# Two graph layers on one core: the attribute terms of the scores move to the setup, and the last stores of the first convolution to GpSimd

**Trace summary.** The page is one execution under the profiler, slowest core; times in us unless marked ns, Lnnn a source line. Parts: engine busy times, 40 slices in busy tenths (PEclk is TensorE's granted clock), DMA queues, the critical chain, the costliest instruction groups (busy, mean ns, idle before and its releaser), DMA issues. The chain is left out here.

```text
span 8333.6 us, 151283 instructions
## 1 busy us (share of the span) xinstructions
PE 3924.0 (47%) x47300; PEld 3210.4 (39%) x47300; DVE 6378.9 (77%) x10212; ACT 1124.6 (13%) x1254; POOL 5520.6 (66%) x5188
## 2 busy tenths in 40 slices
PE   5555766666677000387866576400033333333331
PEld 4544544565566000265656566400022222222221
DVE  8698999999999998199999999999424444444442
ACT  0000000000000676000000000277301111111110
POOL 0377777788777000577778877777337777777776
PEclk9999965677555555555577655555555555555555
DMA  1265444455257776242245326799413333333332
GB/s 53 50 184 148 127 115 115 139 175 156 74 159 232 268 276 232 32 109 51 47 129 156 100 46 197 234 324 324 158 39 79 79 79 79 78 79 79 78 79 55
DMA packets 580247, 1086.07 MB, mean 130 GB/s; under 512 B 176366, under 2 KB 281364, under 8 KB 580170
## 3 DMA queue, kind: packets, MB, share of 16 engines
q1 hardware_dynamic: 298986, 699.06, 25.8%
q0 software_dynamic: 168864, 186.13, 12.5%
q10 hardware_dynamic: 112320, 200.03, 6.6%
HBM read 689.72 MB, written 394.99 MB: 130 GB/s over the span
## 5 line engine op out<-in xcount | busy, mean ns | idle before, releaser
L550 POOL DMA_INDIRECT got<-table,src_i x3232 | 3686.3, 1141 | 985.2 <-issue 985.2
L1462 POOL DMA_INDIRECT e_got<-b_table,e_index x1616 | 1526.3, 945 | 499.4 <-issue 401.5
L1499 DVE TENSOR_TENSOR e_pre<-e_a,e_got 128x256 f32<-128x256 f32 x404 | 174.2, 431 | 1098.1 <-DMA e_got<-b_table,e_index 1080.1
L1545 PE MATMUL e_tp<-ident,e_pre 128*128 128x128 f32 x808 | 277.4, 447 | 1143.6 <-DVE e_pre L1499 1143.6
L949 PE MATMUL fp<-pp,x_t 128*128 128x98 bf16 x9696 | 610.0, 237 | 343.5 <-DVE x_t L912 343.5
L949 PEld LDWEIGHTS fp<-pp,x_t 128*128 128x128 bf16 x9696 | 576.2, 116 | 377.3 <-issue 377.2
L1253 DVE TENSOR_TENSOR_SCAN s_run<-s_same,msg 128x1552 f32<-128x1552 bf16 x202 | 684.1, 3387 | 7.0
L1217 ACT ACTIVATE acc<-s_run 128x1552 f32<-128x1552 f32 x202 | 602.2, 2981 | 325.1 <-DVE s_run L1253 325.1
L1545 PEld LDWEIGHTS e_tp<-ident,e_pre 128*128 128x128 f32 x808 | 117.1, 204 | 1218.2 <-issue 654.1
L1110 PE MATMUL segps<-ident,last 128*97 128x128 f32 x2 | 1.0, 500 | 1206.0 <-PEq L130 1206.0
L868 PE MATMUL gp<-g_val,g_lo 128*128 128x49 bf16 x9696 | 564.3, 214 | 0.0
(11 more groups left out here) (262 smaller groups left out, 8492.1 us busy)
## 6 DMA issues: line engine op xcount, KB each, us to landing
rows<-acc SPq DMA_DIRECT2D x202, 776.0 KB, 3.9
s_back<-flow SPq DMA_DIRECT2D x202, 528.0 KB, 4.9
x_los<-lo_rows SPq DMA_DIRECT2D x202, 512.0 KB, 3.8
x_losi<-lo_rows SPq DMA_DIRECT2D x202, 512.0 KB, 4.7
flow<-got ACTq DMA_DIRECT2D x174, 528.0 KB
got<-table,src_i POOLq DMA_INDIRECT x3232
row_starts<-zero ACTq DMA_DIRECT2D x202, 256.0 KB
s_att<-in_edge_attr SPq DMA_DIRECT2D x202, 256.0 KB, 5.1
```

Source lines behind the costliest of these rows:

```text
L550: pool.indirect_dma_start(got[:, r, t], None, table, bass.IndirectOffsetOnAxis(ap=src_i[:, b * BT + t:b * BT + t + 1], axis=0)).then_inc(g ...
L1462: pool.indirect_dma_start(got[:, u, t], None, b_table, bass.IndirectOffsetOnAxis(ap=index[:, u, t:t + 1], axis=0)).then_inc(gathered[u], 16)
L1545: last = pe.transpose(tp[u % 2][:, t // 2 * P:(t // 2 + 1) * P], pre[:, u, t:t + 2].rearrange("p t f -> p (t f)"), ident[:, :])
```

**Timings so far.**

| what | number |
| --- | --- |
| time, median of three runs | 8350.24 us |
| profiled execution, and its span | 8335.39 us, 8333.6 us |
| mean granted TensorE clock | 0.606 |
| VectorE busy | 6378.9 us, 77% of the span |
| GpSimd busy | 5520.6 us, 66% |
| TensorE busy | 3924.0 us, 47% |
| ScalarE busy | 1124.6 us, 13% |
| first layer norm (end of the setup) begins | 278.29 us |
| 0 to 290 us: VectorE busy, granted clock | 238.40 us, 1.00 |
| 900 to 2650 us: VectorE busy, granted clock | 1706.87 us, 0.64 |
| last store of gathered rows in the first convolution is issued | 2701.33 us |
| first ScalarE instruction of `messages` in the first convolution | 2716.50 us |
| 2750 to 3300 us: VectorE busy, DMA share | 526.58 us, 0.78 |
| 5400 to 5900 us: VectorE busy, DMA share | 478.57 us, 0.94 |
| float32 matmul with 128 moving columns in the last layer, mean | 447 ns |

**Computes.**

```python
def _kgconv(x, src, dst, e, W, b, ai_w, ai_b, aj_w, aj_b, ew_w, ew_b):
    x = x @ W.T + b
    x_i = x[dst]
    x_j = x[src]
    alpha = x_i @ ai_w.T + ai_b + (x_j @ aj_w.T + aj_b) + (e @ ew_w.T + ew_b)
    alpha = jax.nn.leaky_relu(alpha, NEG_SLOPE)
    m = jax.ops.segment_max(alpha, src, num_segments=N_NODES)
    ex = jnp.exp(alpha - m[src])
    s = jax.ops.segment_sum(ex, src, num_segments=N_NODES)
    alpha = ex / (s[src] + 1e-16)
    msg = alpha * (x_j + e)
    out = jax.ops.segment_sum(msg, dst, num_segments=N_NODES)
    return jax.nn.relu(out)
...
e = r @ rel_w.T + rel_b
x = _kgconv(feat, src, dst, e, c1_lin_w, ...)
x = jax.nn.relu(x)
x = _kgconv(x, src, dst, e, c2_lin_w, ...)
```

**Modification.** The attributes are also laid out feature by feature on the host, as 128 rows (four quarters of the edges, 32 features each) of 51,712 edges. In the setup TensorE multiplies each span of 512 columns by a matrix of both weight vectors, which gives eight rows; ScalarE copies them from PSUM and stores them to `term_rows`, and at the setup's end `z[0]` and `z[1]` are loaded from there. ScalarE issues the loads and the stores. `leaders` and `peaks` lose their attribute work. `KEPT_EARLY` becomes (18, 18) and `EXP_AFTER` (16, 12); the clearing of `row_starts` is split between the convolutions.

```diff
-KEPT_EARLY = (NBATCH // RING, NBATCH // RING * 3 // 4)
-EXP_AFTER = (NBATCH // RING * 3 // 4, NBATCH // RING // 2)
+QUARTERS = P // R
+SPAN = P * BT // QUARTERS
+TURNS = NBATCH // RING
+FIRST_TURNS = (TURNS + 1) // 2
+KEPT_EARLY = (TURNS * 3 // 4, TURNS * 18 // 25)
+EXP_AFTER = (TURNS * 16 // 25, TURNS * 12 // 25)
...
+                    for r in range(RING):
+                        sp.wait_ge(terms_out[r], 16 * ((NBATCH - 1 - r) // RING + 2))
+                    for k in range(2):
+                        sp.dma_start(z[k][:, :], term_rows[k * QUARTERS:(k + 1) * QUARTERS, :].rearrange("q m -> (q m)")
+                                     .rearrange("(p t) -> p t", p=P)).then_inc(terms_back, 16)
+                    sp.wait_ge(terms_back, 32)
+
+                @block.scalar
+                def _(act):
+                    for r in range(RING):
+                        act.sem_inc(terms_out[r], 16)
+                    act.sem_inc(terms_copied, 2)
+
+                    def load(b, r):
+                        act.dma_start(attr_in[:, r], attr_t[:, bass.ds(b * SPAN, SPAN)]).then_inc(attr_loaded[r], 16)
+
+                    def copy(b, r, turn):
+                        act.wait_ge(terms_ready, b + 1)
+                        act.wait_ge(terms_out[r], 16 * turn)
+                        act.activation(terms[:, r], terms_p[r % 2][0:2 * QUARTERS, :], ACT.Copy).then_inc(terms_copied, 1)
+                        act.wait_ge(terms_copied, b + 3)
+                        act.dma_start(term_rows[:, bass.ds(b * SPAN, SPAN)], terms[:, r]).then_inc(terms_out[r], 16)
+
+                    for b in range(RING + 1):
+                        if b:
+                            copy(b - 1, b - 1, 1)
+                        load(b, b % RING)
+                    with act.Fori(0, TURNS - 1) as i:
+                        for u in range(1, RING + 1):
+                            copy(i * RING + (u + RING - 1), (u - 1) % RING, i + 2)
+                            load(i * RING + (u + RING), u % RING)
+                    for b in range(NBATCH - 1, NBATCH):
+                        copy(b, b % RING, b // RING + 1)
...
+                    def attr_terms(b, r, turn):
+                        pe.wait_ge(attr_loaded[r], 16 * turn)
+                        pe.wait_ge(terms_copied, b + 1)
+                        pe.matmul(terms_p[r % 2][0:2 * QUARTERS, :], v_q[:, :, :].rearrange("p k q -> p (k q)"),
+                                  attr_in[:, r], start=True, stop=True).then_inc(terms_ready, 1)
...
-                    accumulate(pe, add_batch)
+                    over_batches(pe, attr_terms, 0, FIRST_TURNS)
+                    add_batch(0, 0, start=True)
+                    with pe.Fori(0, TURNS // 2) as i:
+                        for u in range(1, 2 * RING + 1):
+                            add_batch(i * (2 * RING) + u, u % RING)
+                            if u % 2 == 0:
+                                attr_terms((i + FIRST_TURNS) * RING + u // 2, u // 2 % RING, i + (FIRST_TURNS + u // 2 // RING + 1))
+                    for b in range(NBATCH - RING, NBATCH):
+                        add_batch(b, b % RING, stop=b == NBATCH - 1)
...
-                        dve.tensor_tensor(prod[:, r % 2], att[:, r], mid(v[:, 0, 1:R + 1], [P, BT, R]), ALU.mult)\
-                           .then_inc(prod_ready, 1)
-                        maxima(b, r)
-                        dve.wait_ge(prod_ready, b + (RING + 1))
-                        dve.tensor_reduce(z[0][:, bass.ds(b * BT, BT)], prod[:, r % 2], AX.X, ALU.add).then_inc(terms, 1)
...
-                    def edge_terms(b, r, turn):
-                        dve.wait_ge(att_in[r], turn * 16)
-                        dve.wait_ge(terms, b + 1)
-                        dve.tensor_tensor(prod[:, :, :], att[:, r], mid(v[:, 1, 1:R + 1], [P, BT, R]), ALU.mult)\
-                           .then_inc(prod_ready, 1)
-                        dve.wait_ge(prod_ready, b + (RING + 1))
-                        dve.tensor_reduce(znext[:, bass.ds(b * BT, BT)], prod[:, :, :], AX.X, ALU.add).then_inc(terms, 1)
...
```

More of the change, by code:

```diff
@@ L48 @@
 RING = 4
-KEPT_EARLY = (NBATCH // RING, NBATCH // RING * 3 // 4)
-EXP_AFTER = (NBATCH // RING * 3 // 4, NBATCH // RING // 2)
 assert NBATCH % RING == 1
+QUARTERS = P // R
+SPAN = P * BT // QUARTERS
+TURNS = NBATCH // RING
+FIRST_TURNS = (TURNS + 1) // 2
+assert TURNS % 2 == 1
+KEPT_EARLY = (TURNS * 3 // 4, TURNS * 18 // 25)
+EXP_AFTER = (TURNS * 16 // 25, TURNS * 12 // 25)
+assert TURNS - KEPT_EARLY[0] <= EXP_AFTER[1]
 FW = D + 2
@@ L109, in gnn_kernel @@
                c2_w, c2_b, c2_ai_w, c2_ai_b, c2_aj_w, c2_aj_b, c2_ew_w, c2_ew_b,
-               w1, b1, w2, b2, src_t, out):
+               w1, b1, w2, b2, src_t, attr_t, out):
     ctx = ExitStack()
@@ L165, in gnn_kernel @@
         const_rows = dram("const_rows", [8, BT * P], BF16)
+        term_rows = dram("term_rows", [2 * QUARTERS, EP // QUARTERS], F32)
         src_i = sb("src_i", [P, W], I32)
@@ L231, in gnn_kernel @@
             hist = pb("hist", [P, NB], F32, c)
+            rel_q = sb("rel_q", [D, QUARTERS, R], F32, c)
+            v_q = sb("v_q", [P, 2, QUARTERS], F32, c)
+            attr_in = sb("attr_in", [P, RING, SPAN], F32, c)
+            terms = sb("terms", [2 * QUARTERS, RING, SPAN], F32, c)
+            terms_p = [pb(f"terms_p{j}", [P, SPAN], F32, c) for j in range(2)]
+            v_ready, terms_ready, terms_copied, terms_back = (sem(f"t_{n}") for n in ("v", "re", "co", "ba"))
+            attr_loaded = [sem(f"t_lo{r}") for r in range(RING)]
+            terms_out = [sem(f"t_ou{r}") for r in range(RING)]
             edges_in, small_in, made = sem("edges_in"), sem("small_in"), sem("made")
@@ L251, in _ @@
                     sp.dma_start(ew[:, 1:2], c2_ew_w.rearrange("a d -> d a")).then_inc(small_in, 16)
+                    for q in range(QUARTERS):
+                        sp.dma_start(rel_q[:, q], rel_w).then_inc(small_in, 16)
                     for k, b in enumerate((c1_ai_b, c1_aj_b, c1_ew_b, c2_ai_b, c2_aj_b, c2_ew_b)):
@@ L305, in _ @@
                     then(dve.tensor_scalar(below[:, :], iota[:, :], lane[:, 0:1], None, ALU.is_gt))
+                    then(dve.memset(v_q[:, :, :], 0.0))
+                    dve.wait_ge(proj_done, 2)
+                    for q in range(QUARTERS):
+                        own = slice(q * R, (q + 1) * R)
+                        dve.tensor_copy(v_q[own, :, q], small[own, 448:450]).then_inc(v_ready, 1)
                     dve.wait_ge(edges_in, 80)
-                    dve.wait_ge(small_in, 16 * 11)
+                    dve.wait_ge(small_in, 16 * (11 + QUARTERS))
                     then(dve.tensor_scalar(tmp_i[:, :], dst_i[:, :], P - 1, None, ALU.bitwise_and))
@@ L384, in _ @@
                 def _(pe):
-                    pe.wait_ge(small_in, 16 * 11)
+                    pe.wait_ge(small_in, 16 * (11 + QUARTERS))
                     pe.wait_ge(chain, 7)
@@ L391, in _ @@
                     last.then_inc(proj_done, 1)
+                    pe.matmul(small[:, 448:450], rel_q[:, :, :].rearrange("d q r -> d (q r)"), ew[:, :], start=True, stop=True)
                     pe.transpose(small[0:R + 1, 128:128 + D], rel_aug[:, :], ident[0:D, 0:D]).then_inc(proj_done, 1)
                     pe.sem_inc(hot_used, 2)
+                    pe.wait_ge(v_ready, QUARTERS)
+                    def attr_terms(b, r, turn):
[3 more added lines that the diff above has]
+                                  attr_in[:, r], start=True, stop=True).then_inc(terms_ready, 1)
                     def add_batch(b, r, start=False, stop=False):
@@ L565, in store, with keep_first, keep_second @@
                 act.dma_start(wide[:, bass.ds(b * BT, BT), :], got[:, r]).then_inc(kept[r], 16)
-                if clear:
+                if clear is not None:
                     for half in range(2):
-                        act.dma_start(blank[:, bass.ds(b * BT + half * HB, HB), :],
+                        act.dma_start(blank[:, bass.ds((b + clear) * BT + half * HB, HB), :],
                                       zero[:, :].rearrange("p (t f) -> p t f", f=D)).then_inc(cleared, 16)
-            over_batches(act, store, begin, end)
+            if clear and begin == 0:
+                act.wait_ge(gathered[0], 16 * BT)
+                act.dma_start(wide[:, 0:BT, :], got[:, 0]).then_inc(kept[0], 16)
+                with act.Fori(begin, end) as i:
+                    for u in range(1, RING + 1):
+                        store(i * RING + u, u % RING, i + (u // RING + 1))
+            else:
+                over_batches(act, store, begin, end)
+        def keep_first(act, got, gathered, kept, begin, end):
+            keep(act, got, gathered, kept, begin, end, 0)
+        def keep_second(act, got, gathered, kept, begin, end):
+            rest = TURNS - KEPT_EARLY[0]
+            if begin == 0:
+                keep(act, got, gathered, kept, 0, rest, KEPT_EARLY[0] * RING)
+                begin = rest
```

(45 more changed lines are left out.)

**Forecast.** The prediction took VectorE to bound the first convolution and a serial ring the setup: about 235 us gained against a setup about 295 us longer, net 60 us slower, 8,410 us, range 8,325 to 8,500.

**Outcome.** New time over old: 1.0149, so slower.

The changed kernel took 8476.7 us, median of four runs (8468.71 to 8479.16), beside 8351.22 us for the kernel before: a ratio of 1.0149, 95% interval 1.0131 to 1.0166. It is slower by about 125 us, twice the 60 us forecast; the time lies in the stated range.

A forecast was written before the change was run, and what follows sets the result against it.

The forecast's parts named there:

- this ring: Setup: each span's load, matmul, copy and next load run in sequence without prefetch, 5.3 us a span, 101 times, 535 us.
- the setup's growth at 295 us: Setup: with 101 spans and the reload of both vectors it ends near 575 us instead of 278 us.
- 0.9 us at full clock: Setup, a span's matmul on TensorE: four times a 128-column matmul's 447 ns, halved.
- the other terms: Setup, per span: load 2.3 us plus 0.8 us for 256 KB, copy 0.65 us, issues and semaphores 0.7 us.
- 327 us off VectorE: First convolution: products, sums and attribute waits beside the lane maxima and the peaks disappear, together 327 us.
- 70 to 110 us back at the Exp: First convolution: VectorE waits this long because ScalarE must store batch 64 before the Exp.
- counted 235 us: First convolution: the gain left of 327 us after VectorE's wait at the Exp, about 235 us.
- somewhat later: First convolution: batch 64's store, at 1,827.7 us before, would go out later once the stage ahead shrinks; no size given.
- 26.2 us of waiting for attributes: First convolution, beside the lane maxima: VectorE's wait for attributes, 26.2 us, counted among the 327 us removed.
- The rest held: After the Exp: messages overlap the last gathers and stay bound by VectorE; the second convolution hardly moves.

**Why the prediction was right in its direction and too small.**

**The main cause.** The change is slower because its setup runs load, matmul, copy and next load one after another, 101 times: 5.84 us each, and the setup ends at 633.7 us instead of 278.3 us. With the loads issued four spans ahead and nothing else altered, the setup ended at 384.4 us and the kernel took 0.9848 of the time before instead of 1.0149. The forecast named this ring as the cost, and that held. With the count batches moved forward between the spans, VectorE's wait of 242.7 us for the first of them shrank to at most 8.5 us and the time didn't move (ratio 1.0149): that wait was a symptom.

**The setup: one term mis-sized.** The forecast put a span at 5.3 us and the setup's growth at 295 us; they were 5.84 us and 355 us. These 60 us are nearly all of the miss of 65 us (60 us forecast, 125 us measured). The step that failed is the matmul, put at "0.9 us at full clock". It took 1.87 us, 98 us more over 101 spans, of which the other terms gave some 50 us back; with the matmul done twice, a span became 1.62 us longer on the mean, so it does stand in the ring. The other terms came out a little under the forecast, which had taken only 2.3 us of the load from a row and estimated the rest: the load 2.74 us (3.1 forecast), the copy to the store's issue 0.61 (0.65), the issues 0.56 (0.7).

"Full clock" is what failed in that term. The trace of the kernel before gives a granted clock of 1.00 for its first 290 us, and this case shows that such a row is no evidence of the speed of a matmul (below): all 202 matmul instructions of the changed kernel's spans took 1014 to 1061 ns, two to a span, and a span's matmul took the same 1.87 us where another run's granted clock was 0.50. With the loads ahead, while spans followed each other every 1.7 us, the same matmul took 1.02 us.

The working behind 0.9 us had an error besides. It took the mean of 447 ns of a matmul with 128 columns four times, 1.79 us, and halved that. Before the halving this is near the 1.87 us measured, but by luck, for the 447 ns are one instruction, and a span's matmul is two:

```profile
L1577 PE MATMUL e_tp<-ident,e_pre 128*128 128x128 f32 x808 | 277.3, 447 | 1161.9 <-DVE e_pre L1531 1161.9
...
L455 PE MATMUL terms_p<-attr_in,v_q x202: 1014/1040/1061, 30.4 to 618.6; 128*8 128x512 f32 x101
```

The first row is 808 transposes in 808 instructions, the second 101 spans in 202. One instruction of 512 columns took 1.04 us and not 1.79 us, and two of them, overlapping, 1.87 us: one error hid the other.

The Trainium skill, "TensorE: Matmul & The Clock Gate", section "What's actually happening", says that the array's default state is the throttled one and activity releases it. The two durations of the same matmul, 1.87 us in the sparse ring (TensorE busy 97.88 of 308 us) and 1.02 us in the dense stretch of the run with the loads ahead (14.27 of 25 us), agree. The second part of the changed kernel's setup doesn't bear it out: TensorE was busy 254.42 of 289 us there, and the matmul still took 1.87 us. What released the faster speed stays open.

**The convolution: the gain was right, and its parts were not.** The forecast took 327 us off VectorE, the attribute work beside the lane maxima and beside the peaks. It gave 70 to 110 us back at the Exp, the exponential of the scores, which ScalarE runs only after the stores set ahead of it, the last of them batch 64's, and counted 235 us. Measured: 121.6 and 149.5 us shorter in the two stages, 271 us, and 37 us longer at the Exp, which leaves 234 us. The 327 us were 56 us too much, and the wait was shorter for it: VectorE came later to an Exp whose time the store sets. That mechanism held. The Exp ran 1570.4 us after the start of the first layer norm, 235 us sooner than in the kernel before (1805.6 us). The gain up to the Exp thus hangs on the store of batch 64 alone, which went out 1567.2 us after that start and before the change 1549.4 us; the forecast had put it "somewhat later" without working the 18 us out, and that they fitted is luck.

Two errors are in the 327 us.

- Means of single instructions were added, but neighbours overlap on VectorE. Beside the lane maxima a batch's product and sum have means of 732 and 727 ns, 1.46 us. The products started 3.46 us apart, and after the change a batch's two reductions follow in 2.29 us (six in 6.87 us), so the pair was worth 1.17 us, 118 us for 101 batches and not 147. Two products before, and the reductions after:

```profile
499.54 0.73 DVE L740 TENSOR_TENSOR prod<-att,v 128x512 f32<-128x512 f32 x1
...
503.00 0.74 DVE L740 TENSOR_TENSOR prod<-att,v 128x512 f32<-128x512 f32 x1
...
849.75 6.87 DVE L799 TENSOR_REDUCE lane_max<-mpl 128x1024 f32 x6
```

- 26.2 us of waiting for attributes was counted as removed. It is one wait at the stage's start, and after the change the first lane maximum waits 24.7 us at the same place, for TensorE, which there waits 24.4 us for other loads.

**The Exp.** With one turn of stores (four batches) less ahead of the Exp, VectorE's wait there went from 37.3 to 1.7 us and the kernel was 35 us faster (ratio 1.0107 against 1.0149): a pure loss by a setting, not the cause of the slowdown.

**The rest held.** The messages of the first convolution took as long beside the last gathers as alone (585.4 and 585.6 us), and the second convolution moved by 6.5 us.

What stays open: the two traces differ by 115 us ahead of the last layer, the medians by 125 us, and what the other 10 us are isn't shown. The last layer's 18.5 us don't explain them. It took 2285.0 us in the trace after, where its gathers were busy for 1544.6 us, and 2266.5 us in the one before (1526.3 us); in the run with the count batches moved, which has the changed kernel's ratio of 1.0149, it took 2267.3 us. The kernel before itself took 8351.22 us beside the changed kernel and 8331.95 us beside the experiments, and its trace is of an execution of 8335.39 us. Of the settings, only the stores ahead of the first Exp were tried alone; the later stores by GpSimd and the split clearing were not.

**What to carry to other kernels.**

When work is taken off a busy engine and put on idle ones, write down what each step waits for before adding up the engines' times: here 0.6 us of ScalarE and 1.9 us of TensorE a span became 5.8 us, because each load was issued behind the copy of the span before although there were four buffers. A long wait of a third engine for the work queued behind such a ring says where the time shows, not where it arises; test the ring by its period. Where an engine waits for the later of two things, an error in the time of the earlier one only changes the wait: size the later one first. And where instructions of one engine overlap, take the value of one from the distance between starts with and without it, not from its mean duration.

**What the runs showed of the hardware.**

The granted clock of a stretch need not tell the speed of the matmuls in it. The windows view of the changed kernel's setup, the ring alone and the second part (us, then busy us of PE, PEld, DVE, ACT, POOL with instructions, granted clock, DMA share, GB/s):

```profile
30.00:338.00 308.00, 97.88 (x105) 5.33 (x106) 55.22 (x66) 30.48 (x52) 0.00 (x0) 1.00 0.21 67
338.00:627.00 289.00, 254.42 (x1715) 160.77 (x1713) 164.26 (x199) 28.94 (x49) 0.00 (x0) 1.00 0.17 52
```

one span of its second part, where count batches run between the spans:

```profile
606.21 1.87 PE L455 MATMUL terms_p<-attr_in,v_q 128*8 128x512 f32 x2 [0.64 <-DMA attr_in<-in_attr_t]
```

and of the run with the loads ahead, its dense first stretch and its second part:

```profile
39.00:64.00 25.00, 14.27 (x28) 1.28 (x28) 20.16 (x26) 8.22 (x14) 0.00 (x0) 1.00 0.58 163
140.00:370.00 230.00, 230.00 (x1559) 145.27 (x1557) 151.91 (x183) 26.54 (x45) 0.00 (x0) 0.50 0.19 52
```

A span's matmul took 1.87 us in both stretches of the changed kernel, 1.02 us in the dense stretch and 1.87 us in the last one. So at a granted clock of 1.00 it ran at the speed that belongs to 0.50 (the level of 1.2 GHz) in two stretches and at nearly twice that in a third. TensorE's busy share doesn't tell them apart: it was busy 97.88 of 308 us and 254.42 of 289 us in the slow stretches, 14.27 of 25 us in the fast one. Why the column shows 1.00 for the ring wasn't tried. The Trainium skill, "TensorE: Matmul & The Clock Gate", section "Seeing it yourself", warns that the clock events of a trace have been observed to be unreliable on this chip; the slow and the fast stretches at 1.00 agree.

The mean duration of an instruction is not what it adds to a stage. A span's two matmul instructions have a mean of 1.04 us and take 1.87 us together, and a product and a sum of 128x512 on VectorE have means of 732 and 727 ns and were worth 1.17 us.
